# Attention with relative positions: other steps for the items that make the next band

**Trace summary.** One profiled execution on the slowest core, in us unless ns is written; L12 is line 12 of the kernel. 1 busy time (PEld: TensorE's weight loads), 2 busy tenths in 40 slices (PEclk: granted clock), 3 DMA queues, 4 the chain that ended last, 5 costly groups with the idle time before them and its releaser, 6 DMA issues. The chain is left out here.

```text
span 4307.0 us, 90998 instructions
## 1 busy us (share of the span) xinstructions
PE 3640.3 (85%) x30396; PEld 2257.3 (52%) x30396; DVE 2757.9 (64%) x5240; ACT 2069.7 (48%) x3009; POOL 826.1 (19%) x497
## 2 busy tenths in 40 slices
PE   7699999999999999999936599869789984699990
PEld 4244444444444444444413488557644443599990
DVE  6578787888878787888826444532255555457773
ACT  6266666666666666666602222222233232346661
POOL 0522222222222222222200000000000000423335
PEclk9599999999999999999967699989889995899995
DMA  6411111111111111111151111000000001336654
GB/s 220 125 45 39 35 29 39 32 39 33 33 39 38 31 32 36 36 40 27 38 145 35 56 29 29 0 20 0 22 0 0 0 0 48 134 106 229 232 201 122
DMA packets 188626, 257.86 MB, mean 60 GB/s; under 512 B 72169, under 2 KB 147785, under 8 KB 182409
## 3 DMA queue, kind: packets, MB, share of 16 engines
q1 hardware_dynamic: 170781, 173.84, 13.8%
q0 software_dynamic: 17376, 78.13, 5.2%
HBM read 196.40 MB, written 68.29 MB: 61 GB/s over the span
## 5 line engine op out<-in xcount | busy, mean ns | idle before, releaser
L842 DVE TENSOR_TENSOR att_kmax<-att_kmax,ring 128x512 f32<-128x512 f32 x1980 | 1300.3, 682 | 192.8 <-PE ring L504 180.0
L714 ACT ACTIVATE att_prob<-score 128x1024 f32<-128x1024 f32 x1024 | 1037.4, 1023 | 578.5 <-DVE score L870 358.4
L504 PE MATMUL ring<-att_q,att_k 96*128 96x512 bf16 (+3 forms) x2508 | 773.0, 359 | 45.7 <-DVE att_kmax L842 26.3
L504 PE MATMUL score<-att_q,att_k 128*128 128x512 bf16 (+3 forms) x2434 | 628.4, 353 | 45.4 <-issue 29.1
L602 PE MATMUL oacc<-att_prob,att_v 128*32 128x256 f32 (+1 forms) x8704 | 558.0, 376 | 0.0
L504 PEld LDWEIGHTS ring<-att_q,att_k 96*128 96x128 bf16 x2508 | 234.4, 98 | 468.5 <-DVE att_kmax L842 236.8
L602 PEld LDWEIGHTS oacc<-att_prob,att_v 128*32 128x32 f32 x8704 | 266.6, 109 | 272.7 <-issue 171.7
L767 POOL PARTITION_ALL_REDUCE att_allmax<-att_kmax x66 | 214.2, 3245 | 986.9 <-DVE att_kmax L842 981.1
L1921 POOL DMA_INDIRECT slots<-moe_xtok,places x64 | 64.2, 1003 | 1564.0 <-ACT moe_xtok L2108 1544.8
L504 PEld LDWEIGHTS score<-att_q,att_k 128*128 128x128 bf16 x2434 | 218.0, 101 | 211.8 <-ACT att_prob L714 47.7
L824 DVE TENSOR_TENSOR ring<-ring,att_band 128x147 f32<-128x147 f32 (+2 forms) x726 | 206.7, 285 | 148.4 <-PE ring L504 118.3
(11 more groups left out here) (265 smaller groups left out, 6486.8 us busy)
## 6 DMA issues: line engine op xcount, KB each, us to landing
att_qband<-q_parts SPq DMA_DIRECT2D x216, 64.0 KB, 2.2
att_q<-q_parts SPq DMA_DIRECT2D x216, 64.0 KB, 2.2
att_k<-k_late SPq DMA_DIRECT2D x216, 64.0 KB, 2.2
att_k<-k_early SPq DMA_DIRECT2D x216, 64.0 KB, 2.2
slots<-in_blank SPq DMA_DIRECT2D x1, 9984.0 KB, 33.4
moe_xg<-slots SPq DMA_DIRECT2D x39, 256.0 KB, 2.9
results<-moe_y SPq DMA_DIRECT2D x39, 256.0 KB, 2.2
ffn_wb<-router_rows SPq DMA_DIRECT2D x64, 128.0 KB, 3.3
```

Of the source, the lines that this page charges most:

```text
L504: mm = nc.tensor.matmul(out[:, c - a:d - a], k[early][u][0:rows, kt * P:(kt + 1) * P], q[u][0:rows, c:d], start=True, stop=True)
L714: nc.scalar.activation(prob[f % NPROB][:], score[f % 2][:], ACT.Exp, scale=0.25).then_inc(exp_done, 1)
L842: nc.vector.tensor_tensor(here, here, acc[:], ALU.max).then_inc(again_read, 1)
```

**Old kernel.**

| | before |
|---|---|
| time, median of 3 (us) | 4319.97 (4319.6 to 4321.68) |
| the profiled execution (us) | 4309.1 |
| its span (us) | 4307.0 |
| TensorE busy, whole span (us) | 3640.3 (85%) |
| VectorE busy (us) | 2757.9 (64%) |
| ScalarE busy (us) | 2069.7 (48%) |
| GpSimd busy (us) | 826.1 (19%) |

**Computes.**

```python
idx = jnp.clip(pos[None, :] - pos[:, None], -MAX_REL, MAX_REL) + MAX_REL
rk2 = rel_k[idx]
rv2 = rel_v[idx]
attn1 = jnp.einsum('bhqd,bhkd->bhqk', q, k)
attn2 = jnp.einsum('bhqd,qkd->bhqk', q, rk2)
attn = jax.nn.softmax((attn1 + attn2) / scale, axis=-1)
w1 = jnp.einsum('bhqk,bhkd->bhqd', attn, v)
w2 = jnp.einsum('bhqk,qkd->bhqd', attn, rv2)
```

**Modification.** The band items were issued in steps 1, 3, 5, ..., 21 of the even head. They are now issued in steps 1, 3, 5, 7, 9, 19, 21, 23, 25, 27 and 29. The value items stay in steps 1, 3, 5 and 7.

```diff
@@ -290,6 +290,7 @@
 VG = P // 4
 VALUE_ITEMS = [("value", w, w + WV) for w in range(0, VG, WV)]
 REL_OUT = 2 * 4 * 16
+ITEM_STEPS = [1, 3, 5, 7, 9, 19, 21, 23, 25, 27, 29]
 
 
 def attention_plan():
@@ -300,7 +301,8 @@
     for u in range(HEADS):
         todo = VALUE_ITEMS if u % 2 else BAND_ITEMS
         for s in range(STEPS):
-            item = todo[s // 2] if s % 2 and s // 2 < len(todo) else None
+            steps_of = [n for n in ITEM_STEPS if n < 8] if u % 2 else ITEM_STEPS
+            item = todo[steps_of.index(s)] if s in steps_of else None
             steps.append((u, s // KT, s % KT, item))
     return steps
```

**Outcome.** Change in run time: -0.53%.

| | before | after |
|---|---|---|
| time, median (us) | 4320.62 (5 executions, 4319.6 to 4322.68) | 4296.6 (5 executions, 4294.04 to 4303.67) |
| ratio after to before | | 0.9947, 95% interval 0.9933 to 0.9962 |
| span of the profiled execution (us) | 4307.0 | 4294.4 |

The kernel is faster by 24.0 us by the medians; the interval of the ratio stands for 16 to 29 us. The profiled execution of before took 4309.1 us, 11.5 us under its median, so the two spans lie only 12.6 us apart.

A forecast was written before the change was run, and what follows sets the result against it. TensorE was taken to bound steps without a window, VectorE windowed ones. Three full items (1.2 us) and the small one (0.3) save 1.5 us a pair, 24 us over 16 pairs: 4296 us, between 4284 and 4310.

The forecast's parts named there:

- A full item (one with 16 window positions) in a step without a window: Attention loop, steps whose key tile reaches no window: TensorE has no idle time, an item costs 1.01 us, all on the path.
- In a step with a window a full item: Attention loop, windowed steps: an item costs about 0.62 us; three moved there save 3 x (1.01 - 0.62) = 1.2 us.
- The reason: Windowed steps: VectorE adds the band, busy 10.10 of 10.17 us; part of an item goes into TensorE's waiting for VectorE.
- The small item: Last band item, 6 columns, step 21 to 29: costs 0.38 us before and about 0.1 after, worth 0.3 us.
- The sum: Attention loop, pair of heads: 1.5 us saved a pair, 24 us over 16 pairs.
- way to a slower kernel: New steps like value-item steps (5.03 us per two): 4.9 us growth against 3.0 + 0.4 saved, near 4344 us; slower 0.05.
- way to a larger gain: New steps of the items: if TensorE alone counted there (3.85 us per two steps), the gain would be about 32 us.

**Why the prediction was right.**

The forecast was 4296 us, the median 4296.6. The main cause of the gain is that, on balance, three full items and one small one a pair moved from steps in which TensorE is the limit to steps in which VectorE is, where TensorE waits anyway: a full item costs 1.01 us in the first kind and 0.59 in the second. The second kind are the steps with a window, in which VectorE adds the band to the score and to a chunk. With VectorE's maximum cut to half its width in the steps of the second half, so that TensorE is the limit there too, a full item costs 0.95 us, and the kernels with the old and the new steps take 4236.4 and 4234.1 us, the same within their intervals.

Point by point:

- A full item (one with 16 window positions) in a step without a window was put at 1.01 us, from ten steps without items (14.20 us) and ten with five (19.23). Taking four delays out of these ten steps made them 4.03 us shorter, 1.01 each. The Trainium skill (TensorE: Matmul & The Clock Gate, "Wait — 56ns, not 53.3ns?") gives about 62 ns per matmul as the cost of its decoding in the sequencer with the hardware decoder off; the item's 16 matmuls would be 0.99 us by it, an estimate. The trace agrees in size (1.01 us, 63 ns each), but it doesn't show how a matmul is decoded.
- In a step with a window a full item was put at 0.62 us, from steps of the first half of the queries that had items before; 0.59 was measured in the second half. Borrowing the row of the other half was sound: both stretches with items take about the same, 12.04 and 11.95 us.
- The reason was named as VectorE's work: in six steps with a window and without items it is busy for 10.10 of 10.17 us, and TensorE waits for it. TensorE's own busy time there, 9.79 us, hides how much room there was: with the lighter maximum TensorE did the same work in 8.84 busy us, which puts the room at 1.33 us. By the pace of steps without items or windows, 1.42 us, six steps would take 8.52 us and the room would be 1.65; but that flatters it, since a step with a window has more matmuls (87 in six, against 121 in ten: the kernel splits them at the diagonal). Both are estimates. Three items wanted 3.03 us and the stretch grew by 1.78, so 1.25 fell into that room, nearly all of it by the first estimate. With the lighter maximum the six steps took 8.95 us, the room shrank to between 0.11 and 0.43, and three items added 2.86.
- The small item was put at 0.38 us in its old step and 0.1 in its new one; moved alone it showed 0.42 and 0.14, a gain of 0.28 us a pair and of 3.5 us by the medians (0.9 to 9).
- The sum, 1.5 us a pair and 24 us over 16 pairs, is what the trace shows for a pair (118.23 to 116.74 us) and what the medians show for the kernel. That the two meet within a microsecond is partly chance: between the two profiled executions the loop, from its first to its last exponential, shrank by 18.1 us (1947.0 to 1928.9), not 24. About 3 of the missing 6 us are clock losses in two of the loop's eight passes of four heads, told below. Another 1.5 are the loop's first head, which took 70.46 us instead of 70.41: TensorE waits there once for a DMA (att_q<-att_glo), for 5.9 us before and 8.6 after, so that time freed ahead of this wait was spent in it. The rest, a little over 1 us, lies at the turns of the loop and was not taken apart. Behind the loop, where nothing was changed, the profiled execution of after took 5.3 us more (2152.7 to 2158.0 us from the last exponential to the end); with a first exponential 0.15 us later, that leaves the 12.6 us between the spans.
- The forecast's way to a slower kernel, that the new steps would behave like those of odd heads with value items (the side items for the relative values; 5.03 us for two steps with one), did not come: they take 11.95 / 3 = 3.98 us for two. Nor did its way to a larger gain, that TensorE alone would count there (3.85 us for two). Between 1000 and 1180 us the trace of before counts 664 matmuls for eight value items, 83 each, and 16 for a full band item; the forecast had taken the price of a heavier item for that of a heavier step.

The Trainium skill (VectorE: DVE Perf Modes, "The TRN2 errata — SBUF-src ops pay a fixed extra latency per instruction") gives (N + 151) / 0.96 ns for an fp32 addition of two tensors of N columns; 256 and 512 columns would take 424 and 691 ns by it, an estimate. The trace is near it for a maximum with one operand in PSUM: 415 and 684 ns. Half the width thus saved 269 of 684 ns by the trace, and VectorE still had 7.43 us of work in the six steps.

**What to carry to other kernels.**

Side work costs its full time in steps that its own engine limits and less where another engine does; read the limiting engine step by step, not from shares over the span, and move side work there. Price the room by the time that the engine needs for the same work where nothing else holds it (8.84 us here, against 10.17), since its busy time in the slower steps (9.79 of 10.17 us) hides the room. The room is finite: three items wanted 3.03 us, found about 1.3 and used 1.25. And a gain ahead of a wait that ends at its own time, like that for the DMA in the first head, is not kept.

**What the runs showed of the hardware that was not expected.**

At each of the seven turns of the loop, in the execution of before, TensorE's granted clock falls to 0.50, the lower level of 1.2 GHz. Windows of 4 us of the kernel before at one turn:

```profile
940.00:944.00 4.00, 0.99 (x4) 0.54 (x5) 0.01 (x1) 0.89 (x1) 3.25 (x1) 0.58 0.10 23
944.00:948.00 4.00, 3.60 (x24) 1.68 (x22) 2.79 (x7) 1.80 (x4) 0.00 (x0) 0.50 0.35 112
948.00:952.00 4.00, 4.00 (x32) 1.98 (x30) 2.28 (x6) 2.56 (x5) 1.75 (x1) 0.64 0.49 132
952.00:956.00 4.00, 4.00 (x48) 2.46 (x46) 3.61 (x11) 3.00 (x5) 3.67 (x4) 1.00 0.41 100
```

TensorE had worked 0.99 of 4 us in the first of them. The turn, with the first half head behind it, took between 38.68 us (mean granted clock 0.96) and 41.98 us (0.88) in one and the same execution, so seven turns alone can move the kernel by some microseconds: their sum was 283.4 us before and 288.0 with the small item moved alone, though that run does the same in them.

In two of the eight passes after the change the clock also fell inside a pass, where an odd head ends and an even one begins. Windows of 2 us of the kernel after, first from a pass in which it stayed, then from one in which it fell:

```profile
576.00:578.00 2.00, 1.27 (x8) 0.52 (x7) 2.00 (x7) 1.32 (x3) 1.61 (x1) 1.00 0.00 0
578.00:580.00 2.00, 2.00 (x29) 1.51 (x30) 1.75 (x5) 1.84 (x4) 1.63 (x1) 1.00 0.05 13
580.00:582.00 2.00, 2.00 (x28) 0.99 (x20) 1.82 (x6) 1.35 (x3) 0.00 (x0) 1.00 0.11 29
...
816.00:818.00 2.00, 1.27 (x11) 0.57 (x10) 2.00 (x6) 1.51 (x3) 1.81 (x1) 1.00 0.00 0
818.00:820.00 2.00, 2.00 (x28) 1.38 (x26) 1.75 (x5) 1.75 (x4) 1.44 (x1) 0.89 0.06 17
820.00:822.00 2.00, 2.00 (x20) 0.84 (x12) 0.82 (x3) 1.25 (x2) 0.00 (x0) 0.50 0.09 26
```

TensorE had been busy 1.27 of 2 us in both, yet in one the clock went to half. The half head took 29.75 us instead of 28.22 in these two passes, 1.53 us more each. It fell in no pass of the traced execution of before, but in one of the run that moved the small item alone, where the half head took 32.77 us instead of 31.25; so the change is not needed for it. Why it fell in one pass and not in another stays open.
